# Second expert layer: slots in two groups, and its results combined in three places

**Profile.** The page is one execution under the profiler, slowest core; times in us unless marked ns, Lnnn a source line. Parts: engine busy times, 40 slices in busy tenths (PEclk is TensorE's granted clock), DMA queues, the critical chain, the costliest instruction groups (busy, mean ns, idle before and its releaser), DMA issues.

```text
span 667.8 us, 9604 instructions
## 1 busy us (share of the span) xinstructions
PE 537.5 (80%) x3268; PEld 420.3 (63%) x3268; DVE 451.2 (68%) x981; ACT 346.6 (52%) x632; POOL 377.0 (56%) x308
## 2 busy tenths in 40 slices
PE   8988888997958495569747965998788888889986
PEld 5666558996837353456435634553356788889965
DVE  3444682553614699979797999999759554644637
ACT  3444551442413769645994598688041343434443
POOL 1011115455555188988888689699541666666550
PEclk9989998997978787759856995798878999999998
DMA  4234002742121354543325334444100111111114
GB/s 126 78 133 165 25 4 57 275 132 60 49 51 53 128 196 164 188 168 138 126 91 182 127 130 145 173 139 139 34 18 5 44 37 45 33 39 41 32 53 150
DMA packets 33679, 66.29 MB, mean 99 GB/s; under 512 B 6449, under 2 KB 20342, under 8 KB 33120
## 3 DMA queue, kind: packets, MB, share of 16 engines
q1 hardware_dynamic: 27136, 44.31, 20.2%
q0 software_dynamic: 4768, 9.32, 5.5%
q10 hardware_dynamic: 1728, 12.06, 5.1%
HBM read 57.60 MB, written 8.52 MB: 99 GB/s over the span
## 4 chain that ended last, share of the span: by engine, by line
PE 39%; DVE 17%; POOL 15%; issue 14%; ACT 6%; another core or an unknown queue 5%; DMA 4%; DVEq 0%; POOLq 0%; SPq 0%; ACTq 0%
POOL w L2108 6%; PE ps L759 6%; PE ps L731 5%; PE ps L767 5%; PE ps L743 4%; PE ps L735 4%; POOL wide L2108 3%; DVE wide L1967 3%; DMA w<-bc_rows 2%; DVE ps L1960 2%; PE ps L825 2%; DVE w L1967 2%; DVE work L1646 1%; PE ps L923 1%
## 5 line engine op out<-in xcount | busy, mean ns | idle before, releaser
L2196 POOL DMA_INDIRECT rows<-xn_rows,source x78 | 77.1, 989 | 79.7 <-DVE place L1655 24.8
L1967 DVE TENSOR_TENSOR_SCAN wide<-work,ps 128x512 f32<-128x512 f32 x86 | 99.8, 1202 | 1.8 <-ACT work L1357 1.8
L1960 DVE TENSOR_TENSOR ps<-ps,w 128x512 f32<-128x512 f32 x128 | 81.7, 684 | 6.3 <-DMA w<-bc_rows 6.2
L2108 POOL TENSOR_TENSOR wide<-wide,w 128x1024 f32<-128x1024 f32 x22 | 51.9, 2358 | 30.9 <-DVE wide L1967 30.1
L1705 DVE TENSOR_TENSOR wide<-wide,ps 128x512 f32<-128x512 f32 x39 | 26.8, 686 | 51.3 <-PE ps L735 31.2
L1357 ACT ACTIVATE work<-work,a_neg 128x512 f32<-128x512 f32 x86 | 56.6, 711 | 7.9 <-POOL work L2092 3.9
L923 PE MATMUL ps<-ident,w 128*128 128x128 f32 x192 | 36.9, 356 | 23.7 <-POOL w L2108 23.7
L1695 DVE COPY xT<-ps 128x128 f32<-128x128 f32 x78 | 22.1, 286 | 48.2 <-PE ps L753 22.7
L767 PE MATMUL ps<-work,wide 128*128 128x128 f32 x312 | 45.4, 293 | 8.5 <-issue 8.4
L759 PE MATMUL ps<-xT,wide 128*128 128x128 f32 x312 | 44.7, 289 | 8.8 <-DVE xT L1695 6.3
L2108 POOL TENSOR_TENSOR w<-wide,w 128x1024 f32<-128x1024 f32 (+1 forms) x21 | 48.9, 2329 | 4.1 <-DVE wide L1967 3.8
(11 more groups left out here) (348 smaller groups left out, 1285.9 us busy)
## 6 DMA issues: line engine op xcount, KB each, us to landing
w<-bc_rows SPq DMA_DIRECT2D x64, 512.0 KB, 3.7
w<-in_w ACTq DMA_DIRECT2D x2, 2304.0 KB, 9.6
wg<-in_wg ACTq DMA_DIRECT2D x1, 2304.0 KB
wu<-in_wu ACTq DMA_DIRECT2D x1, 2304.0 KB
wd<-in_wd ACTq DMA_DIRECT2D x4, 576.0 KB
w<-y_choice SPq DMA_DIRECT2D x8, 256.0 KB, 4.3
y_slots<-yout SPq DMA_DIRECT2D x20, 64.0 KB
rows<-xn_rows,source POOLq DMA_INDIRECT x78
```

Of the source, the lines that this page charges most:

```text
L1960: V.tensor_tensor(dbu[:, h, :], du[:, h, :], bc_all[j % 4][:, 0:S], ALU.mult).then_inc(dbu_set, 1)
L1967: V.tensor_tensor_scan(st[n % 3][:, h, :], dA[n % 3][:, h, :], dbu[:, h, :], 0.0, ALU.mult, ALU.add).then_inc(st_set if h else st_half, 1)
L2108: G.tensor_tensor(hc[j % 4][:, 0:own, :], st[n % 3][:, 0:own, :], bc_all[j % 4][:, S:2 * S].unsqueeze(1).to_broadcast([P, own, S]), ALU.mu ...
L2196: G.indirect_dma_start(out=xin[i % RING][:, :], out_offset=None, in_=xn_rows, in_offset=bass.IndirectOffsetOnAxis(ap=source[:, i:i + 1], a ...
```

**Old kernel.**

| | us |
|---|---|
| three timed runs | 665.73, 666.3, 667.03 |
| median | 666.3 |
| the profiled execution | 669.74 |
| its span, first to last instruction | 667.8 |

**Reference program.**

```
x = layernorm(x + attention(x))
x = layernorm(x + experts_0(x))        # silu MLP, 8 experts, top 2, and a shared expert
x = layernorm(x + state_space(x))      # selective scan of 16 states
x = layernorm(x + experts_1(x))

def experts_1(x):                      # 2048 rows
    w, i = top_k(softmax(x @ w_router), 2);  w = w / (sum(w) + 1e-8)
    out = sum over the 2 chosen e:  w_e * ((silu(x @ w_gate[e]) * (x @ w_up[e])) @ w_down[e])
    return out + (silu(x @ ws_gate) * (x @ ws_up)) @ ws_down
```

**Modification.**

- `GROUPS[1]` becomes `(2, 3)`: pairs of batches 0 to 2 first, then those of batch 3. Routing in layer 1 so has two groups, and `later(g)` says which tiles a group shifts.
- SP loads batches 0 to 2 when the slots that can hold their pairs have been scattered, which are the first 31 (`READY[2]`), and batch 3 when all have.
- `combine` becomes `combine_part(b, k)`, k of 0 to 3 for first choice, second choice, statistics, their sum. Batch 0's parts stand in slot steps 36 to 39 on VectorE, the parts of 1 and 2 behind the slots.
- TensorE weighs batch 3 only; `weights_at` has 8 matrices and not 16.
- The product of the shared expert of batch 3 (second half) goes from GpSimd to VectorE (`shared_product`), between batch 1 and batch 2, and reads its second factor from PSUM; ScalarE's copy of it goes.
- VectorE's `pull_mean` of batches 0 to 2 comes after all three are combined.
- ScalarE loads the set `natural_log_exp_and_others` in place of those of Exp and Ln, at the end of `moe(0)` and, in `states(b)`, right behind `activate` and `activate_z`.

```diff
-        GROUPS = ((0, 1, 2, 3), (3,))
+        GROUPS = ((0, 1, 2, 3), (2, 3))
...
-                for k in range(RING):
-                    sp.wait_ge(*ys_sent[l][k].at(16 * fetches(k)))
                 for b in range(NB):
+                    if b in (0, NB - 1):
+                        for k in range(RING):
+                            sp.wait_ge(*ys_sent[l][k].at(16 * (fetches(k) if b else (READY[NB - 2] - k + RING - 1) // RING)))
...
             def weigh(b, q):
                 t = b * QT + q
-                mm_(sum_tile(b, q), ident[:, :], tile_of(base[1], t) if b == 2 else x_tile(t), start=(b == 2), stop=False)
+                mm_(sum_tile(b, q), ident[:, :], x_tile(t), start=False, stop=False)
...
-            pe.wait_ge(weights_set, 4 * QT)
-            pe.wait_ge(*sT_set[1].at(NB * HB))
+            pe.wait_ge(weights_set, 2 * QT)
+            pe.wait_ge(*product_set.at(2))
             for q in range(QT):
                 for j in range(HB):
                     mm_(sum_tile(3, q), own_T[3][:, j, q * P:(q + 1) * P], wd[:, NE * HID + j * D:NE * HID + (j + 1) * D],
                         start=(j == 0), stop=False)
-            pe.wait_ge(gathered[2], 32)
-            for q in range(QT):
-                last = weigh(2, q)
-            last.then_inc(summed, 1)
             pe.wait_ge(gathered[3], 32)
...
-                        A(th[j % 2], bank(4 + j % 2), ACT.Silu)
-                        cp(ga[j % 2], bank(6 + j % 2)).then_inc(gate_set[1].sem, 1)
+                        silu = A(th[j % 2], bank(4 + j % 2), ACT.Silu)
+                        if b < NB - 1:
+                            silu = cp(ga[j % 2], bank(6 + j % 2))
+                        silu.then_inc(gate_set[1].sem, 1)
...
                     if i == ROUTED - 2:
-                        act.preload_act_table(ACT.Exp)
+                        act.preload_act_table_set(LN_EXP)
                         soft_exp()
-                    if i == ROUTED - 1:
-                        act.preload_act_table(ACT.Ln)
...
-                    last = A(x_tile(t), tile_of(base[1], t) if b < 2 else sum_tile(b, t % QT), ACT.Identity, bias=pull[:, t:t + 1], scale=inv2[:, 0, t:t + 1])
+                    last = A(x_tile(t), tile_of(base[1], t) if b < NB - 1 else sum_tile(b, t % QT), ACT.Identity, bias=pull[:, t:t + 1], scale=inv2[:, 0, t:t + 1])
...
                         activate(b + 1)
+                        act.preload_act_table_set(LN_EXP)
...
                         activate_z(b + 1)
+                        act.preload_act_table_set(LN_EXP)
...
-                        own, shp = slice(g * QT, NT), [P, NT - g * QT, NE]
-                        to = moved[g - 1][:, own, :] if g < 3 else late[:, :, :]
+                        own, shp, to = later(g)
...
-                    if l and 0 <= i < 4 * QT:
-                        b, c, q = i // (2 * QT), i // QT % 2, i % QT
-                        t = (b + 2) * QT + q
-                        V.tensor_scalar(weights_at[b][c][q], ident[:, :], gates[c][:, t:t + 1], None, ALU.mult).then_inc(weights_set, 1)
+                    if l and 0 <= i < 2 * QT:
+                        c, q = i // QT, i % QT
+                        t = (NB - 1) * QT + q
+                        V.tensor_scalar(weights_at[c][q], ident[:, :], gates[c][:, t:t + 1], None, ALU.mult).then_inc(weights_set, 1)
+                    if l and i >= ROUTED - 3:
+                        combine_part(0, i - (ROUTED - 3))
...
-                    for b in range(2):
-                        combine(l, b)
-                        variances(l, b)
-                        if b:
-                            pull_mean(l, b - 1)
-                    for b in range(2, NB):
-                        tail_stats(b)
-                        variances(l, b)
-                        pull_mean(l, b - 1)
+                    for b in range(1, NB - 1):
+                        for k in range(4):
+                            combine_part(b, k)
+                        if b == 1:
+                            shared_product()
+                    for b in range(NB - 1):
+                        pull_mean(l, b)
+                    tail_stats(NB - 1)
+                    variances(l, NB - 1)
                     pull_mean(l, NB - 1)
...
+            def combine_part(b, k):
+
+                own = range(b * QT, b * QT + QT)
+                dve.wait_ge(dve_step, steps.n)
+                if k < 2:
+                    dve.wait_ge(gathered[b], 32)
+                    dve.wait_ge(*base_set[1].at(b + 1))
+                    for t in own:
+                        steps.mark(V.scalar_tensor_tensor(out=base_tile(1, t), in0=y_tile(1, k, t), scalar=gates[k][:, t:t + 1],
+                                                          in1=base_tile(1, t), op0=ALU.mult, op1=ALU.add))
+                elif k == 2:
+                    for t in own:
+                        steps.mark(V.bn_stats(all_stats[:, t, :], base_tile(1, t)))
+                else:
+                    for t in own:
+                        steps.mark(V.bn_aggr(all_mv[:, t, :], all_stats[:, t, :]))
+                    variances(1, b)
+
+            def shared_product():
+
+                for j in (2, 3):
+                    dve.wait_ge(*gate_set[1].at(HB + j + 1))
+                    dve.wait_ge(*sh_ps[1].at((NB - 1) * HB + j + 1 - 2 * HB))
+                    V.tensor_tensor(own_T[3][:, j, :], th[j % 2], bank(6 + j % 2), ALU.mult).then_inc(product_set.sem, 1)
...
             moe(1)
-            pool.wait_ge(*sy_ps[1].at(1))
-            shared_mult(3, (2, 3))
```

More of the change, by code:

```diff
@@ L202, in build @@
         base = [wide[:, 0:T], area(0, T)]
-        weights_at = [[[w2[:, ((b * 2 + c) * QT + q) * P:((b * 2 + c) * QT + q + 1) * P] for q in range(QT)] for c in range(2)] for b in range(2)]
+        weights_at = [[w2[:, (c * QT + q) * P:(c * QT + q + 1) * P] for q in range(QT)] for c in range(2)]
         y_k = [w1[:, k * T:(k + 1) * T] for k in range(2)]
@@ L370, in sum_tile @@
         def sum_tile(b, q):
-            return ps[:, 0 if b == 2 else (3, 1, 2, 4)[q], q * P:(q + 1) * P]
+            return ps[:, (3, 1, 2, 4)[q], q * P:(q + 1) * P]
         def slot_steps(step):
@@ L384, in build @@
         GATE_AT = (1, 5, 8, 11)
+        LN_EXP = "natural_log_exp_and_others"
         def out_bank(b, q):
@@ L1043, in weigh @@
                 t = b * QT + q
-                mm_(sum_tile(b, q), ident[:, :], tile_of(base[1], t) if b == 2 else x_tile(t), start=(b == 2), stop=False)
+                mm_(sum_tile(b, q), ident[:, :], x_tile(t), start=False, stop=False)
                 for c in range(2):
-                    last = mm_(sum_tile(b, q), weights_at[b - 2][c][q], tile_of(y_k[c], t), start=False, stop=(c == 1))
+                    last = mm_(sum_tile(b, q), weights_at[c][q], tile_of(y_k[c], t), start=False, stop=(c == 1))
                 return last
@@ L1608, in routing, with later @@
                     moved = (eq, posk, late)
+                    def later(g):
+                        t = (groups[g - 1] + 1) * QT
+                        own = slice(t, NT)
+                        return own, [P, NT - t, NE], moved[g - 1][:, own, :] if g < 3 else late[:, :, :]
                     for g in range(1, n):
-                        own, shp = slice(g * QT, NT), [P, NT - g * QT, NE]
-                        to = moved[g - 1][:, own, :] if g < 3 else late[:, :, :]
+                        own, shp, to = later(g)
                         steps.mark(V.tensor_tensor(to, pos[:, own, :], held_by[:, g, :].unsqueeze(1).to_broadcast(shp), ALU.is_ge))
@@ L1619, in routing @@
                     for g in range(1, n):
-                        own = slice(g * QT, NT)
-                        to = moved[g - 1][:, own, :] if g < 3 else late[:, :, :]
+                        own, shp, to = later(g)
                         link(V.tensor_tensor(pos[:, own, :], pos[:, own, :], to, ALU.add))
@@ L1771, in tail_stats @@
                 for q in range(QT):
-                    if b == 2 and q == 0:
-                        dve.wait_ge(summed, 1)
-                    if b == 3 and q % 2 == 0:
-                        dve.wait_ge(summed, 2 + q // 2)
+                    if q % 2 == 0:
+                        dve.wait_ge(summed, 1 + q // 2)
                     steps.mark(V.bn_stats(all_stats[:, b * QT + q, :], sum_tile(b, q)))
@@ L1785, in add_base @@
                                 ALU.add).then_inc(base_set[l].sem, 1)
-            def combine(l, b):
-                own = [base_tile(l, b * QT + q) for q in range(QT)]
-                if l:
+            def combine_part(b, k):
+                own = range(b * QT, b * QT + QT)
+                dve.wait_ge(dve_step, steps.n)
+                if k < 2:
                     dve.wait_ge(gathered[b], 32)
-                dve.wait_ge(*base_set[l].at(b + 1))
-                for k in range(2):
-                    for q in range(QT):
-                        t = b * QT + q
```

(10 more changed lines are left out.)

3 lines of the change are left out of this document (2 added, 1 removed).

**Forecast.** No single engine bounds the kernel; its chain is spread over TensorE, VectorE and GpSimd. End -1.97, second routing +0.79, table loads -0.52 and slots 0 sum to -1.70 us, taking the median from 666.3 to 664.6 us, range 662.4 to 667.2.

**Effect.** Run time went down by 0.62%.

The changed kernel takes 662.88 us (median of 20 runs, 659.25 to 669.13), the kernel before 667.29 in the same measurement (20 runs, 661.08 to 674.9): ratio 0.9938, 95% interval 0.9918 to 0.9959. That is 4.4 us less by the medians where 1.7 were forecast; the time lies in the stated range, near its lower end. A second measurement of the same kernel has medians of 669.55 (12 runs) and 672.71 (29 runs), 3.2 us apart. The ratios leave out runs over 1.5% above the fastest of their kernel; where one or two low times make these many (4 of 12 in the second measurement, 5 of 12 in one experiment), I go by the medians of all runs.

What follows compares the result with a forecast made beforehand.

Steps and rivals of the forecast that it cites:

- The end: After the last slots: TensorE starts 0.5 us later, weighs 2.64 less, ScalarE adds 0.17; -1.97 us in all.
- Routing: Second routing: two groups add four short operations on VectorE's path ahead of TensorE's table, +0.79 us.
- Slots: Slot loop: batch 0's first choice hides in VectorE's wait for TensorE; 0 us taken, 0 to +3 for transfers.
- Table loads: ScalarE: eight loads of 1.283 us go, but only VectorE's wait for the first row broadcast counts, -0.52 us.
- no drop of the clock at the end: Rival: the last down projection runs at full clock, 3.5 us, another 1.7 gained; about 662.9 us, chance 0.13.
- The eaten gain: Rival: TensorE's low clock covers the last down projection, 7.0 us and not 5.25, cancelling the gain; 666.3 us, chance 0.27.
- the slower case: Rival: the low clock covers TensorE's weighing at the end too; about 668.9 us, chance 0.11 including 0.04 for transfers.

Runs made afterwards that it cites:

- the matmuls ahead of the router: 8 matmuls without use ahead of the second router, in the changed kernel and the kernel before: 668.37 and 671.63 us, against 674.13 for the unaltered kernel before.

**Why the prediction was right, and where it was not.**

**The end: right in mechanism and size.** -1.97 forecast, -2.16 in four of the five profiles with the change's own end (-3.8 in the fifth, with the projection at the full clock). TensorE starts 0.39 later (0.5 forecast), its projection takes 5.44 and not 5.25, the weighing is 2.68 shorter (2.64). ScalarE's last six tiles take 2.32 us and not 2.20, 0.12 for the 0.17 forecast, but it starts on them 0.16 sooner behind TensorE, so that the stretch stays (6.59 for 6.63). That the sum is within 0.2 us is partly luck: its terms miss by 0.1 to 0.2 both ways. From its start to TensorE's end it is 8.1 us (8.0). One reading was off: VectorE's last statistics did not wait for TensorE in the kernel before, VectorE's own chain from 651.31 on was just as late, which leaves the conclusion that both have to come earlier as it was.

**Routing: right**, +0.81 for +0.79, with the groups and never without. **Slots: right**, though not by 128.98 against 129.00, which is luck where the loop takes 129 to 133 us over the 14 profiles; what shows it is the 0.60 us that VectorE still waits for TensorE ahead of the last product.

**Table loads: the step holds, its size was at the low side.** Only the broadcast's wait goes; it was 0.55 in the profiled execution and 0.55 to 1.14 over four, so the term is 0.5 to 1.1 and not 0.52. I had read only the 0.27 us that VectorE waits for ScalarE in batch 1 and passed over the 1.55 us in front of another scan of the same batch. It would have misled me: that wait is TensorE's clock.

So the change's own steps come to -2.16 + 0.81 - 0.5 to 1.1, 1.9 to 2.5 us. The three measurements say 4.4, 3.2 and, with the matmuls ahead of the router in both kernels, 3.3 us.

**What the sum left out: how much the executions differ.** The forecast set one profile against another as if the rest of the kernel stood still. Two stretches outside the change have two levels, 1.1 and 2.3 us apart on the path, and both were at the slow level in the one trace I had, which was 2.4 us above the median of 667.29; both were at the fast one in the first profile of the changed kernel. The stretch ahead of the first state varies by 6.5 us besides. That the time lies in the stated range is therefore partly luck. The forecast's rival with this result, no drop of the clock at the end (662.9), gave the number but not the place: the drop is there in 645.70 to 648.90, and where it was taken away the end fell by a further 1.63 us (1.7 by the rival). The eaten gain (666.3) and the slower case (668.9) did not occur: with 3.0 us of idling the projection was 5.44 in four profiles and 3.81 in one. With 4.2 us of idling it was 6.12, on the way to the 7.0 of that rival.

**Left open**: 0.7 to 2.5 us of the medians' gain. The runs narrow it. A straight line through span and mean granted clock of each run, with one slope for both kernels, puts the changed kernel at the same clock 2.4 us (standard error 0.7) below the kernel before in the second measurement, and 2.0 (0.5) in the pair with the matmuls ahead of the router: an estimate, but it is what the steps add up to. The rest goes with the clock, whose mean is higher with the change (0.894 against 0.890, and 0.897 against 0.894 in the pair). Why it is higher is not shown. That the change shifts the odds of the two levels would explain it: batch 2's projection was fast in 4 of the 10 profiles with the new table set and in none of 4 with the old loads. The times point to the table set too: the changed kernel with the old loads gained nothing that its runs can tell (0.9996, 0.9964 to 1.0027), while with the new ones, in other measurements, it has 0.9938 (0.9918 to 0.9959) and 0.9912; the wait of 0.5 to 1.1 us explains at most 0.0017 of that. Against it, the table set alone gave the kernel before 0.2 us. Fourteen profiles can't settle that, and no run was made that holds the clock up at batch 2's projection.

**What to carry to other kernels.**

Before an edit of one or two microseconds is priced from one trace, look for stretches where the granted clock is 0.50 with waiting engines behind them: they may be at another level in the next execution. Work without use in TensorE's idle time ahead of them cost nothing at the last projection, which started 8.38 us behind the last slot's product with it and 8.39 without. A wait that names ScalarE can be TensorE's clock one step up; follow it to the engine in front before counting what a shorter ScalarE is worth. When the last engine of a tail gets faster, reorder the small operations of the others in the same edit (here the means), or they take the gain back: 1.3 of 3.1 us.

**What the hardware showed that I had not expected.**

The level of the clock in the same instructions of the same kernel changes from one execution to the next: 1.96 or 3.14 us for four matmuls, 3.98 or 6.30 for the step ahead of the counts. Runs of one kernel follow it: over the 20 runs of the changed kernel the span falls as the mean granted clock rises (correlation -0.77; 657.4 us at 0.901, 667.3 at 0.890). And a 16-element integer operation of VectorE takes 0.17 us, or 1.14 beside a GpSimd multiplication.
